# First graph layer: the edge sums accumulate onto a table of normalized rows

**Profile.** How to read it: one execution, slowest core, us unless ns; L and a number is a source line. 1 busy time by engine, 2 the same in 40 slices (tenths; PEclk the granted TensorE clock), 3 DMA queues, 4 the chain that set the end, 5 groups by cost and what they waited for, 6 DMA issues and landing times. The chain is left out here.

```text
span 4647.0 us, 65278 instructions
## 1 busy us (share of the span) xinstructions
PE 3430.5 (74%) x15164; PEld 1992.5 (43%) x15164; DVE 3204.4 (69%) x10234; ACT 2611.0 (56%) x7608; POOL 2918.3 (63%) x2865
## 2 busy tenths in 40 slices
PE   2543288699999799994996999678846659973332
PEld 2433133477777333332662343245522225543331
DVE  2322299688888578876886888679978868863332
ACT  2322299588888577772774777546657725530000
POOL 5777677477777677756887875135577500037776
PEclk7666599899999899997998999889978879975555
DMA  8433388566666466655984544289979946653331
GB/s 325 117 98 87 119 283 280 177 236 232 234 232 220 146 208 216 208 187 179 326 291 129 164 158 161 92 292 339 337 240 349 329 150 225 228 175 98 100 95 53
DMA packets 549495, 942.94 MB, mean 203 GB/s; under 512 B 86260, under 2 KB 170261, under 8 KB 547217
## 3 DMA queue, kind: packets, MB, share of 16 engines
q1 hardware_dynamic: 481264, 800.20, 50.6%
q0 software_dynamic: 65856, 113.13, 8.9%
q10 hardware_dynamic: 2016, 25.69, 1.3%
HBM read 563.37 MB, written 381.14 MB: 203 GB/s over the span
## 5 line engine op out<-in xcount | busy, mean ns | idle before, releaser
L1155 DVE TENSOR_TENSOR conv_logits_leaky<-conv_logits_z,conv_logits_sloped 128x512 f32<-128x512 f32 x784 | 518.4, 687 | 116.6 <-ACT conv_logits_sloped L1089 104.3
L1089 ACT ACTIVATE conv_logits_sloped<-conv_logits_z 128x512 f32<-128x512 f32 x784 | 460.2, 596 | 181.6 <-PE conv_logits_z L1051 125.1
L1430 PE MATMUL conv_aggregate_part<-conv_aggregate_weighed,conv_wlc 128*128 128x512 f32 x784 | 362.6, 606 | 38.5 <-DVE conv_aggregate_weighed L1512 38.4
L1051 PE MATMUL conv_logits_z<-conv_logits_hdT,conv_logits_wsum 128*128 128x512 f32 x784 | 369.4, 615 | 11.5 <-DVE conv_logits_leaky L1155 9.2
L1058 PE MATMUL conv_logits_z<-conv_diffT,conv_logits_wl 128*128 128x512 f32 x784 | 352.9, 593 | 0.0
L743 PEld LDWEIGHTS node_chain_o<-node_chain_wmean,node_chain_hT 128*128 128x128 f32 x1568 | 205.8, 205 | 152.4 <-issue 141.2
L1512 DVE TENSOR_TENSOR conv_aggregate_weighed<-conv_aggregate_alpha,conv_diffT 128x512 f32<-128x512 f32 x392 | 255.2, 711 | 10.3 <-DMA conv_aggregate_alpha<-ALPHA 10.3
L1922 PE MATMUL mean_edges_turned<-mean_edges_ident,mean_edges_hs 128*128 128x128 f32 x196 | 54.6, 434 | 277.9 <-DMA mean_edges_hs<-H,idx 277.9
L113 POOL DMA_INDIRECT gat_logits_hs<-H,idx x196 | 219.3, 1119 | 59.9 <-issue 59.2
L743 PE MATMUL node_chain_o<-node_chain_wmean,node_chain_hT 128*128 128x128 f32 x1568 | 245.3, 303 | 1.8 <-ACT node_chain_hT L836 1.7
L119 POOL DMA_INDIRECT AGG<-gine_edges_rows,idx x196 | 194.5, 992 | 82.3 <-issue 81.0
(11 more groups left out here) (294 smaller groups left out, 10712.6 us busy)
## 6 DMA issues: line engine op xcount, KB each, us to landing
conv_aggregate_alpha<-ALPHA SPq DMA_DIRECT2D x392, 256.0 KB, 5.4
HX<-node_chain_hx SPq DMA_DIRECT2D x98, 512.0 KB, 3.1
AGG<-gine_edges_zero ACTq DMA_DIRECT2D x14, 1792.0 KB, 36.2
gine_mlp_x<-x SPq DMA_DIRECT2D x98, 256.0 KB
gine_mlp_agg<-AGG SPq DMA_DIRECT2D x98, 256.0 KB
YT<-gine_mlp_yT SPq DMA_DIRECT2D x98, 256.0 KB, 3.4
node_chain_x<-x SPq DMA_DIRECT2D x98, 256.0 KB, 2.7
node_chain_yT<-YT SPq DMA_DIRECT2D x98, 256.0 KB, 2.7
```

The source lines that it names most:

```text
L1051: pe.matmul(z[h][:, :], wsum[:, h * D:(h + 1) * D], hdT[j % 3][:, :], start=True, stop=True).then_inc(z_done[0], 1)
L1089: act.activation(sloped[(H * (2 * j + c) + h) % S][:, :], z[h][:, :], ACT.Copy, scale=SLOPE).then_inc(sloped_made[c], 1)
L1155: dve.tensor_tensor(leaky[H * c + h][:, :], z[h][:, :], sloped[(H * (2 * j + c) + h) % S][:, :], ALU.max).then_inc(leaky_made[c], 1)
L1430: last = pe.matmul(part[n % 2][:, :], g.wlc[:, h * D:(h + 1) * D], weighed[n % 2][:, h, :], start=(h == 0), stop=(h == H - 1))
```

**Old kernel.**

- median of 3 runs: 4656.88 us
- profiled execution: 4649.41 us
- its span: 4647.0 us
- TensorE busy: 3430.5 us, 74%
- VectorE busy: 3204.4 us, 69%
- ScalarE busy: 2611.0 us, 56%
- GpSimd busy: 2918.3 us, 63%
- mean granted TensorE clock: 0.845 of full
- HBM read, written: 563.37 MB, 381.14 MB

**Reference program.**

```python
h = jnp.maximum(_layernorm(x, axis=-1), 0.0)
# first layer: h are node_feats
msg = jax.nn.relu(node_feats[src] + edge_feats)
agg = jax.ops.segment_sum(msg, dst, num_segments=n_nodes)
h = node_feats + agg
h = jax.nn.relu(h @ W1.T + b1) @ W2.T + b2
mean = jnp.mean(h, axis=0)
var = jnp.var(h, axis=0)
h = (h - mean) * jax.lax.rsqrt(var + BN_EPS) * gamma + beta
# x = x + h, then three more layers
```

**Change tried.** The edge stage now also runs over the 98 node tiles: it loads x, normalizes it, and stores it to a table S, four node tiles for each edge tile. GpSimd issues all 196 gathers first, each into a buffer of its own, then waits until all of S is stored, and issues 196 scatters that add onto S. The sums of an edge tile are turned back into the buffer of its gathered rows. The zero fill, its table and the ring of sum buffers are gone. The perceptron stage loads S alone and transposes it; its normalization and GpSimd's addition are gone.

```diff
@@ gine_edges @@
+def scatter_sum(pool, table, index, rows, bound):
+    return pool.indirect_dma_start(out=table, out_offset=bass.IndirectOffsetOnAxis(ap=index, axis=0),
+                                   in_=rows, in_offset=None, bounds_check=bound, oob_is_err=False, compute_op=ALU.add)
...
+def dense_with_edges(M, N, each, early):
+
+    k = -early
+    for t in range(-early, M + early):
+        yield t, None
+        if t < 0 or t % each == 0:
+            yield None, k
+            k += 1
+    while k < N + 2 * early:
+        yield None, k
+        k += 1
...
-    N, flat, F = g.NTE, g.EP // P, 2 * K
-    fills = g.NP // (TILE * K)
+    N, M, flat, F, X = g.NTE, g.NTN, g.EP // P, 2 * K, 10
+    order = list(dense_with_edges(M, N, 4, 5))
...
+                def load_x(d):
+                    past(sp, s_out[d % X], 16 * (d // X))
+                    sp.dma_start(x[d % X][:, :, :], node_rows(g.x, d)).then_inc(x_in[d % X], 16)
+
+                def store_s(d):
+                    sp.wait_ge(s_made, d + 1)
+                    sp.dma_start(node_rows(g.S, d), x[d % X][:, :, :]).then_inc(s_out[d % X], 16)
+
+                for t, k in order:
+                    if k is None:
+                        lane(t, M, [(4, store_s), (-3, load_x)])
+                    else:
+                        lane(k, N, [(-4, load), (-2, load_keep)])
...
                 def fetch(n):
                     if n >= F:
-                        wait_alone(pool, turned_done, n - F + 1, own)
+                        wait_alone(pool, hs_in[n % F], 64 * (n // F), own)
                     for s in range(SUB):
-                        gather(pool, hs[n % F][:, s, :], g.x[:, :], idx[:, s, n:n + 1]).then_inc(hs_in[n % F], 16)
+                        gather(pool, hs[n][:, s, :], g.x[:, :], idx[:, s, n:n + 1]).then_inc(hs_in[n % F], 16)
 
                 def place(n):
                     if n == 0:
                         wait_alone(pool, idx_made, 1, own)
-                        wait_alone(pool, zeros_out, 16 * fills, own)
+                        for r in range(X):
+                            wait_alone(pool, s_out[r], 16 * len(range(r, M, X)), own)
                     wait_alone(pool, rows_made, n + 1, own)
                     for s in range(SUB):
-                        scatter_last(pool, g.AGG[:, :], idx[:, 8 + s, n:n + 1], rows[n % K][:, s * P:(s + 1) * P], g.NP - 1).then_inc(agg_out[n % K], 16)
-
-                sweep(N, [(0, place), (1 - F, fetch)])
+                        scatter_sum(pool, g.S[:, :], idx[:, 8 + s, n:n + 1], hs[n][:, s, :], g.NP - 1).then_inc(agg_out[n % K], 16)
+
+                for n in range(N):
+                    fetch(n)
+                for n in range(N):
+                    place(n)
...
+                for t, k in order:
+                    if k is None:
+                        lane(t, M, [(2, lambda d: dense.scales(dve, d % X, d + 1)), (0, dense_stats),
+                                    (1, lambda d: dense.moments(dve, d % X, d + 1))])
+                    else:
+                        lane(k, N, [(3, scan), (1, lambda n: norm.scales(dve, n % K, n + 1)), (0, moments)])
...
-                act.wait_ge(zero_set, 1)
-                for f in range(fills):
-                    act.dma_start(g.AGG[f * K * TILE:(f + 1) * K * TILE, :].rearrange("(p a) d -> p (a d)", p=P), zero[:, :]).then_inc(zeros_out, 16)
...
                 def copy_back(n):
                     act.wait_ge(back_done, n + 1)
-                    past(act, agg_out[n % K], agg0 + 64 * (n // K) if n >= K else 0)
-                    act.activation(rows[n % K][:, :], back[n % 2][:, :], ACT.Copy).then_inc(rows_made, 1)
-
-                sweep(N, [(3, relu), (0, lambda n: norm.root(act, n % K, n + 1, eps)), (1, normalize), (5, copy_back)])
+                    act.activation(hs[n][:, :, :].rearrange("p s d -> p (s d)"), back[n % 2][:, :], ACT.Copy).then_inc(rows_made, 1)
+
+                def normalize_dense(d):
+                    act.wait_ge(dense.shift_done, d + 1)
+                    dense.apply(act, x[d % X], x[d % X], d % X, ACT.Relu).then_inc(s_made, 1)
+
+                for t, k in order:
+                    if k is None:
+                        lane(t, M, [(1, lambda d: dense.root(act, d % X, d + 1, eps)), (3, normalize_dense)])
+                    else:
+                        lane(k, N, [(3, relu), (0, lambda n: norm.root(act, n % K, n + 1, eps)), (1, normalize), (5, copy_back)])
@@ gine_mlp @@
-                    sp.dma_start(x[r][:, :, :], node_rows(g.x, n)).then_inc(tile_in[r], 16)
-                    sp.dma_start(agg[r][:, :, :], node_rows(g.AGG, n)).then_inc(tile_in[r], 16)
+                    sp.dma_start(s[r][:, :, :], node_rows(g.S, n)).then_inc(tile_in[r], 16)
...
-                def add(k, i):
-                    r, n = k % RING, i * NB + k
-                    past(pool, turned_done, n + 1 - RING)
-                    pool.wait_ge(h_made, n + 1)
-                    pool.tensor_tensor(flat(s[r]), flat(h[r]), flat(agg[r]), ALU.add).then_inc(s_made, 1)
...
-                pipeline(dve, nb, NB, [
-                    (0, take_stats),
-                    (9, copy_y),
-                    (1, lambda k, i: norm.moments(dve, k % RING, i * NB + k + 1)),
-                    (3, lambda k, i: norm.scales(dve, k % RING, i * NB + k + 1)),
-                    (9, measure_y)])
+                pipeline(dve, nb, NB, [(2, copy_y), (3, measure_y)])
...
-                    pe.wait_ge(s_made, n + 1)
+                    pe.wait_ge(tile_in[r], 16 * (turns(k, i) + 1))
...
-                pipeline(act, nb, NB, [
-                    (0, lambda k, i: norm.root(act, k % RING, i * NB + k + 1, eps)),
-                    (2, normalize), (4, copy_turned), (6, hidden)])
+                pipeline(act, nb, NB, [(0, copy_turned), (1, hidden)])
```

More of the change, by code:

```diff
@@ L262, in gine_edges @@
         rowi, rowf, marks = m.sb("rowi", [P, 3, flat], I32), m.sb("rowf", [P, 3, flat]), m.sb("marks", [P, 2, flat])
-        ident, eps, zero = m.sb("ident", [P, P]), m.sb("eps", [P, 1]), m.sb("zero", [P, K * TILE])
-        hs, ea, rows = m.sbs("hs", [P, SUB, D], n=F), m.sbs("ea", [P, SUB, D], n=6), m.sbs("rows", [P, TILE])
-        keep, sumT = m.sbs("keep", [P, TILE], n=4), m.sbs("sumT", [P, TILE], n=3)
+        ident, eps = m.sb("ident", [P, P]), m.sb("eps", [P, 1])
+        hs, ea, x = m.sbs("hs", [P, SUB, D], n=N), m.sbs("ea", [P, SUB, D], n=8), m.sbs("x", [P, SUB, D], n=X)
+        keep, sumT = m.sbs("keep", [P, TILE], n=6), m.sbs("sumT", [P, TILE], n=3)
         turned, msgT, back = ([m.ps(f"{n}{j}", [P, TILE]) for j in range(2)] for n in ("turned", "msgT", "back"))
-        norm = Norm(m, "norm")
+        norm, dense = Norm(m, "norm"), Norm(m, "dense", ring=X)
+        x_in, s_made, s_out = m.sems("x_in", X), m.sem("s_made"), m.sems("s_out", X)
         src_in, dst_in, rows_in, steps, idx_made, keep_made, stored = (
             m.sem(n) for n in ("src_in", "dst_in", "rows_in", "steps", "idx_made", "keep_made", "stored"))
-        ea_in, keep_in, own = m.sems("ea_in", 6), m.sems("keep_in", 4), m.sem("own")
+        ea_in, keep_in, own = m.sems("ea_in", 8), m.sems("keep_in", 6), m.sem("own")
         hs_in, agg_out = g.fetched, g.scattered
         agg0 = g.start(agg_out, 64 * N // K)
-        cleared, ident_made, tail_set, eps_set, zero_set, zeros_out = (
-            m.sem(n) for n in ("cleared", "ident_made", "tail_set", "eps_set", "zero_set", "zeros_out"))
+        cleared, ident_made, tail_set, eps_set = (m.sem(n) for n in ("cleared", "ident_made", "tail_set", "eps_set"))
         h_made, turned_done, msgT_made, scanned, back_done, rows_made = (
@@ L286, in load @@
                 def load(n):
-                    past(sp, turned_done, n - 5)
-                    sp.dma_start(ea[n % 6][:, :, :], edge_rows(g.ea, n)).then_inc(ea_in[n % 6], 16)
+                    past(sp, turned_done, n - 7)
+                    sp.dma_start(ea[n % 8][:, :, :], edge_rows(g.ea, n)).then_inc(ea_in[n % 8], 16)
                 def load_keep(n):
@@ L295, in load_keep @@
                         sp.wait_ge(stored, 2 * 16)
-                    past(sp, scanned, n - 3)
-                    sp.dma_start(keep[n % 4][:, :], edge_span(g.KEEP, n, P)).then_inc(keep_in[n % 4], 16)
-                sweep(N, [(-4, load), (-2, load_keep)])
+                    past(sp, scanned, n - 5)
+                    sp.dma_start(keep[n % 6][:, :], edge_span(g.KEEP, n, P)).then_inc(keep_in[n % 6], 16)
+                def load_x(d):
[9 more added lines that the diff above has]
+                        lane(k, N, [(-4, load), (-2, load_keep)])
             @block.gpsimd
@@ L325, in _ @@
             def _(dve):
-                dve.memset(zero[:, :], 0.0).then_inc(zero_set, 1)
                 dve.memset(eps[:, :], EPS).then_inc(eps_set, 1)
@@ L356, in moments @@
                     past(dve, h_made, n - K + 1)
-                    norm.take_stats(dve, hs[n % F], n % K)
```

(33 more changed lines are left out.)

**Outcome.** Change in run time: +1.7%.

The changed kernel takes 4739.02 us (median of 8 runs, 4731.77 to 4743.27) beside 4657.71 us for the kernel before in the same comparison: a ratio of 1.0173, 95% interval 1.0162 to 1.0185. It is slower by 81 us. The profiled execution spans 4736.9 us, against 4647.0 us.

The account below looks back on a forecast made before the run. GpSimd's indirect DMAs were taken to bound the edge stage, and ScalarE, then TensorE after the change, the perceptron stage. 4657 + 15 (edge stage) - 55 (perceptron stage) = 4617 us, between 4585 and 4680.

Parts of the forecast that it names:

- an accumulating scatter was taken to cost GpSimd as much as a plain one: Edge stage: assumed an accumulating scatter takes GpSimd as long as a plain one, 0.99 us plus about 0.3 us between.
- The prediction's case for a slower kernel: Edge stage: accumulation makes each scatter 0.4 us dearer, 78 us in all, ending near 4695 us; slower by over 0.2%: 0.23.
- the start of the scatters: Edge stage: after a 25 us start and about 154 + 80 us of ScalarE, with losses, scatters start near 280 us.
- the loss: Edge stage, before the scatters: losses because loads and stores share the DMA engines with the gathers; no separate size given.
- The order of gathers and scatters: Edge stage: gathers first, scatters after, fits the old total only if dense tiles are stored when gathers end, near 265 us.
- The zero fill: Edge stage: it fills the DMA engines until 80 us and is gone, but was not what bounded the stage.
- The perceptron stage: Perceptron stage: normalization leaves ScalarE, TensorE becomes the limit at 2.42 us a tile; 55 us less in sum.
- The shorter start: Perceptron stage: first tile no longer waits for GpSimd's index rows and addition, and the pipeline is shorter, worth about 13 us.
- the tiles: Perceptron stage: 98 tiles at TensorE's 2.42 us take about 237 us in place of 279, 42 us less.
- the way from the last scatter to the next stage: End of the edge stage: 4 us more of tail, beside about 11 us more until the scatters end.

**Why the prediction was wrong.**

The forecast was 4617 us (4585 to 4680), faster by 40 us; the kernel takes 4739 us, slower by 81. The main cause is that a scatter which accumulates holds GpSimd, the engine that sets the pace of the edge stage, for 1.555 us instead of 0.99: 111 us in 196 scatters. The edge stage is longer by 169 us and not by 15, and the perceptron stage shorter by 86 us and not by 55.

- **The step that failed first: an accumulating scatter was taken to cost GpSimd as much as a plain one.** The prediction assumed this and said that no row showed it. The plain scatters of the kernel before last 0.99 us, the accumulating ones 1.555 us, with 0.3 us between them in both; 196 of them take 364 us instead of 253. This one assumption is larger than the whole measured loss: with the plain scatter put back alone, which leaves out the addition, the changed kernel took 4628 us, 111 us less and faster than the kernel before; with accumulation alone put into the kernel before, that took 4768 us, 111 us more. The prediction's case for a slower kernel named this mechanism at 0.4 us a scatter and 4695 us; it was 0.57 us.
- **The second: the start of the scatters.** They wait until the 98 dense tiles (the node tiles normalized into the table S) are stored. The prediction had them start near 280 us: 25 us of start, 154 and 80 us of ScalarE's busy time for 98 dense and 26 edge tiles, and the 21 us left for losses, which it put down to the DMA engines. They started at 333 us. The busy time was right, 235.8 us where 234 was forecast. The failed term is the loss: ScalarE stood 67 us, nearly all of it in each edge step for statistics that VectorE took behind a scan, which itself waited for ScalarE (2.9 us a step). Dense tiles in the same in-order streams inherit that stall. With the scan moved behind the statistics and the scales, nothing else changed, the first scatter came at 283 us and the kernel took 4690 us, 49.5 us less.
- **The order of gathers and scatters.** That all gathers now run ahead, while the scatters wait for the whole table, was seen as the danger. It is what turns the late table into time: the gathers ended at 248 us (the prediction had put that near 265), and GpSimd stood idle for 85 us with no gather left to issue. The price of accumulation does not hang on this order, as the kernel before, which issues gathers and scatters in turn, took the same 111 us more when its scatters accumulated.
- **The zero fill.** The prediction said that it didn't bound the stage. In the kernel before GpSimd waited 22.9 us at its first scatter, on the path, while a load of the scan's mask took 32.5 us and the zero fill held the DMA engines for 76% of the first 80 us. The forecast's sum is not touched by this, as it sets an end of the scatters worked out anew, 537 us, beside the measured 526 us, in which this wait is contained. How much of the wait is the zero fill's alone no run here tells.
- **The perceptron stage: mechanism right, size off.** ScalarE's normalization was the limit, and TensorE became it. The shorter start was forecast at 13 us and gave 11; the tiles were forecast to give 42 us and gave 75. TensorE was taken at 2.42 us a tile, its busy time in the stage before the change; running without a gap it took 2.15 us (180 us busy of 180 for 83.75 tiles, at a granted clock of 1.00 in both kernels). Of the 0.27 us, 0.10 are the matmuls of the second product, which last 0.64 us on average before and 0.59 after, two a tile. The rest is how busy time counts: in the trace, where the ends of matmuls are modelled, a pair that follows at once overlaps the one ahead of it by 0.16 us (one of 1.02 us starts at 800.00, the next at 800.86), and one ahead of a gap counts in full.
- **The sum.** Between the two traces, +111 us for the scatters, +85 - 23 for the waits, -2 for the gathers and -86 for the perceptron stage are +85; their spans differ by 89.9 us, and the medians by 81. Against the forecast, the scatters took 363 us from the first to the last and not 257 (+106), began 53 us later, the way from the last scatter to the next stage got no longer (12.1 us before, 10.8 after, where 4 us more were forecast, -5), and the perceptron stage gave 31 us more: 106 + 53 - 5 - 31 is 123 us, beside 4739 - 4617 = 122. With both costs taken out (plain scatters, which leave out the addition, and the scan last) the kernel took 4581 us, 76 us less than before: the gain that the change aims at is there, and the accumulation and one stall spend twice as much.

**What to carry to other kernels.**

An addition moved into a scatter is not free: on the engine that issues it, it is a longer instruction (1.555 us and not 0.99), and where that engine paces the stage, its count times the difference is the price (196 x 0.57 us here), to be set against the compute that it saves elsewhere. Measure one such instruction before moving the work. When work joins an in-order step, look for pairs of engines that wait for each other within the step: their idle time is paid once a step by all that stands behind. ScalarE's busy share of 78% alone looked like room to spare; busy time and waits added up (235.8 + 67.2 of 303 us) showed that it set the pace, and the order of three calls was worth 50 us. And when a phase waits for a whole table, ask what the pacing engine can still issue meanwhile; here it had nothing left.

**What the runs showed of the hardware.**

The accumulating scatter also moves its data differently. The DMA queue of GpSimd, with nothing else running, in the kernel after (550 to 650 us, 55 scatters) and in the kernel before (500 to 524 us, 19 scatters); columns are packets, MB, share of 16 engines:

```profile
q0 software_dynamic: 7675, 2.76, 33.7%
...
S<-gine_edges_hs,idx POOLq DMA_INDIRECT x55, 3.2
```

```profile
q0 software_dynamic: 608, 0.99, 12.5%
...
AGG<-gine_edges_rows,idx POOLq DMA_INDIRECT x19, 2.2
```

An accumulating scatter makes 7675 / 55 = 140 packets, a plain one 608 / 19 = 32, for the same 0.05 MB; it lands 3.2 us after its issue instead of 2.2, and takes 0.337 x 1600 / 55 = 9.8 us of DMA engine time instead of 0.125 x 384 / 19 = 2.5. None of that was on the path: the DMA engines were two thirds idle. That the 0.57 us more on GpSimd are the making of these extra packets is a fair guess that no run here tests.

The choice of engine was not free: the Trainium skill, "DMA: Bandwidth & Descriptors", section "SWDGE vs HWDGE vs iDMA", says that a transfer which accumulates can only be issued from GpSimd. All 196 accumulating scatters here are GpSimd's, and no run here tries another engine.

The trace shows the first scatter held until the last dense store had landed, 85.0 us of GpSimd's time. The same page of the Trainium skill, section "Rules for kernel authors", gives the ground for such a wait: an accumulating DMA reads its destination and writes it later, and another write that falls in between is lost, so one waits for the earlier DMA's semaphore. Scatters without that wait weren't tried.
